# A gating kernel: odd pieces compressed by ScalarE and TensorE, gate steps in a row, first pieces spread from the parts

**Trace summary.** The page is one execution under the profiler, slowest core; times in us unless marked ns, Lnnn a source line. Parts: engine busy times, 40 slices in busy tenths (PEclk is TensorE's granted clock), DMA queues, the critical chain, the costliest instruction groups (busy, mean ns, idle before and its releaser), DMA issues.

```text
span 253.8 us, 2517 instructions; the slowest of 8 cores (241.4 to 253.8 us)
## 1 busy us (share of the span) xinstructions
PE 184.5 (73%) x876; PEld 70.9 (28%) x876; DVE 203.4 (80%) x275; ACT 126.8 (50%) x171; POOL 19.9 (8%) x24
## 2 busy tenths in 40 slices
PE   0085747765529789988987799879997878787760
PEld 0053323333313323322322233322322222222210
DVE  6364567867634788999999899976689999999991
ACT  2000000000001126966886569665887888888883
POOL 0000000000000001121321112130110000000000
PEclk9999797999968959997999799965579999999996
DMA  5986999999984393679999999741584766776688
GB/s 131 269 290 156 304 281 344 328 325 346 286 309 168 84 390 144 221 282 295 312 313 322 314 384 336 320 165 41 194 321 185 315 279 265 284 309 265 262 331 323
DMA packets 20040, 68.47 MB, mean 270 GB/s; under 512 B 1883, under 2 KB 2779, under 8 KB 20028
## 3 DMA queue, kind: packets, MB, share of 16 engines
q1 hardware_dynamic: 20028, 68.31, 77.7%
HBM read 33.96 MB, written 33.55 MB: 266 GB/s over the span
## 4 chain that ended last, share of the span: by engine, by line
DVE 40%; DMA 29%; PE 16%; SPq 8%; ACT 3%; issue 1%; POOL 0%; ACTq 0%; DVEq 0%
DMA ring<-x 25%; DVE ring L570 22%; DVE dcomp L554 10%; DVE bn L483 7%; PE ps_w L710 6%; PE ps_f L652 4%; DMA out<-ring 3%; SPq L267 2%; PE ps_s L697 2%; SPq L311 2%; ACT ring L428 1%; PE ps_h L680 1%; DMA stacked<-gates 1%; PE ps_h L675 1%; SPq L310 1%
## 5 line engine op out<-in xcount | busy, mean ns | idle before, releaser
L483 DVE BATCH_NORM_STATS2 bn<-ring 128x6 f32<-128x512 f32 x128 | 81.1, 689 | 24.3 <-DMA ring<-x 24.2
L710 PE MATMUL ps_w<-dcomp,wout 64*128 64x512 f32 x256 | 79.5, 696 | 14.8 <-DVE ring L570 14.6
L570 DVE SCALAR_TENSOR_TENSOR ring<-ring,mean,ps_w 128x1024 f32<-128x1024 f32 x63 | 80.0, 1271 | 5.5 <-PE ps_w L710 5.4
L428 ACT ACTIVATE ring<-ring,mean 128x1024 f32<-128x1024 f32 x63 | 72.2, 1149 | 16.3 <-DVE ring L570 16.2
L652 PE MATMUL ps_w<-ring,con 128*64 128x256 f32 x256 | 35.3, 429 | 31.5 <-DMA ring<-x 17.6
L652 PE MATMUL ps_f<-ring,con 128*64 128x256 f32 x256 | 39.0, 434 | 10.4 <-DMA ring<-x 10.4
L411 ACT ACTIVATE dcomp<-ps_s 128x512 f32<-128x512 f32 x64 | 37.2, 585 | 8.3 <-PE ps_s L697 8.2
L554 DVE SCALAR_TENSOR_TENSOR dcomp<-dcomp,con 128x512 f32<-128x512 f32 x49 | 36.2, 741 | 1.9 <-ACT dcomp L411 1.9
L385 ACT ACTIVATE square<-bn 128x128 bf16<-128x128 f32 x2 | 0.7, 371 | 65.7 <-DVE bn L483 65.7
L652 PEld LDWEIGHTS ps_w<-ring,con 128*64 128x64 f32 x256 | 19.3, 152 | 47.0 <-DMA ring<-x 22.3
L710 PEld LDWEIGHTS ps_w<-dcomp,wout 64*128 64x128 f32 x256 | 21.8, 199 | 33.9 <-issue 33.5
(11 more groups left out here) (43 smaller groups left out, 36.7 us busy)
## 6 DMA issues: line engine op xcount, KB each, us to landing
ring<-x SPq DMA_DIRECT2D x30, 1024.0 KB, 12.3
out<-ring SPq DMA_DIRECT2D x29, 1024.0 KB, 4.5
out<-ring SPq DMA_DIRECT2D x5, 512.0 KB, 3.4
ring<-x SPq DMA_DIRECT2D x4, 512.0 KB, 9.8
stacked<-zin SPq DMA_DIRECT2D x4, 128.0 KB, 2.9
out<-ring SPq DMA_DIRECT2D x2, 256.0 KB, 3.7
stacked<-gates SPq DMA_DIRECT2D x2, 128.0 KB, 3.0
sel<-selectors SPq DMA_DIRECT2D x1, 194.0 KB
```

The costliest lines, as they stand in the source:

```text
L428: nc.scalar.activation(xs, xs, ACT.Identity, bias=mean[:, b, 0:1]).then_inc(out_ready, 1)
L483: last = nc.vector.bn_stats(bn[:, row:row + 2].rearrange("p r m -> p (r m)"), ring[:, slot(b, i), k, 2 * j:2 * j + 2].rearrange("p r f -> ...
L570: nc.vector.scalar_tensor_tensor(out=xs, in0=xs, scalar=mean[:, b, 0:1], in1=ps_w[:, n], op0=ALU.subtract, op1=ALU.mult).then_inc(scaled, 1)
L710: last = nc.tensor.matmul(ps_w[:, n, k], wout[rows, b].rearrange("p c h -> p (c h)"), dcomp[rows, q % DEPTH, :], start=True, stop=True)
```

**Starting point.**

- time, median of 3: 256.86 us (256.4 to 258.05)
- the profiled execution: its time: 255.54 us
- its span, slowest core: 253.8 us
- spans of the 8 cores: 241.4 to 253.8 us
- busy: TensorE, VectorE, ScalarE, GpSimd: 184.5, 203.4, 126.8, 19.9 us
- transfers: 68.47 MB, mean 270 GB/s
- chain that ended last, by engine: VectorE 40%, DMA 29%, TensorE 16%, SyncE's queue 8%, ScalarE 3%

**Task.**

```python
z = gn(x)
zt = se(mean(z, axis=2))      # se: 64 -> 16, relu, 16 -> 64, sigmoid
zf = se(mean(z, axis=3))
s = einsum('bctf,oc->botf', zf[:, :, :, None] * zt[:, :, None, :], wf) + bf   # one channel
d = where(s > THRESHOLDS, s, 0)                                               # 23 channels
out = x + (einsum('bktf,ck->bctf', d, wf2) + bf2) * z
```

**Patch.** Odd pieces (`stepped`) take another way in both batches. ScalarE writes relu(s - threshold), then its sign as a 0/1 mask in bf16; TensorE adds to the gain matmuls three bf16 matmuls per block of the mask with threshold x weight, split into three bf16 parts (`wstep`), since s where s > t is relu(s - t) + t where s > t. GpSimd compresses nothing; ScalarE adds the mean to all pieces, as before. VectorE's compress of the even pieces reads `s` in PSUM. The pieces of the first two chunks of each batch are spread from the three parts directly, by four matmuls in place of one. The stacking transfers are issued by ScalarE. All weights and constants come packed in one load, which ScalarE's queue issues with the selectors; before, SyncE issued 17 small loads and one of constants between the first loads of x. A chunk is made of 8 neighbouring rows of a half, in place of two blocks of 4 rows that lie 64 rows apart. In the gate steps of batch 0 the statistics of batch 1 stand after the steps instead of between them.

```diff
-        x_v = x.rearrange("b c (h k i r) f -> b (c h) k i (r f)", h=HALVES, k=BLOCKS, i=CH)
-        out_v = out.rearrange("b c (h k i r) f -> b (c h) k i (r f)", h=HALVES, k=BLOCKS, i=CH)
+        out_by_act = sem("out_by_act")
+        out_by_pool = sem("out_by_pool")
+
+        x_v = x.rearrange("b c (h i k r) f -> b (c h) k i (r f)", h=HALVES, k=BLOCKS, i=CH)
+        out_v = out.rearrange("b c (h i k r) f -> b (c h) k i (r f)", h=HALVES, k=BLOCKS, i=CH)
...
+        def stepped(q):
+
+            return q % PIECES == 1
...
+                d = dcomp[:, q % DEPTH, :]
+                if stepped(q):
+
+                    nc.scalar.activation(d, ps_s[:, n], ACT.Relu, bias=neg_step).then_inc(copied, 1)
+                else:
+                    nc.scalar.activation(d, ps_s[:, n], ACT.Copy).then_inc(copied, 1)
+
+            def mark(b, i, n):
+                q = piece(b, i, n)
+                if not stepped(q):
+                    return
+
+                act.wait_ge(copied, q + 1)
+                nc.scalar.activation(mask[:, q % DEPTH, :], dcomp[:, q % DEPTH, :], ACT.Sign).then_inc(masked, 1)
...
+            act.dma_start(con[:, :], packed).then_inc(weights, 16)
+            act.dma_start(sel[:, :, :], selectors).then_inc(selectors_loaded, 16)
+            act.dma_start(sel_pair[:, :, :], pairs).then_inc(selectors_loaded, 16)
...
+                wv = wout[:, b].rearrange("p c h -> p (c h)")
+                hi, mid, lo = (wstep[:, b, j] for j in range(PARTS))
+                wrest = ps_h[:, P:2 * P]
                 dve.wait_ge(wout_done, WOUT * b + 1)
-                wv = wout[:, b].rearrange("p c h -> p (c h)")
-                nc.vector.tensor_scalar(wv, wv, one_share, None, ALU.add).then_inc(wout_done, 1)
+                nc.vector.tensor_scalar(hi, wv, step, None, ALU.mult).then_inc(wout_done, 1)
+                dve.wait_ge(wout_done, WOUT * b + 2)
+                nc.vector.scalar_tensor_tensor(out=wrest, in0=wv, scalar=step, in1=hi,
+                                               op0=ALU.mult, op1=ALU.subtract).then_inc(wout_done, 1)
+                dve.wait_ge(wout_done, WOUT * b + 3)
+                nc.vector.tensor_copy(mid, wrest).then_inc(wout_done, 1)
+                nc.vector.tensor_scalar(wv, wv, one_share, None, ALU.add)
+                dve.wait_ge(wout_done, WOUT * b + 4)
+                nc.vector.tensor_tensor(lo, wrest, mid, ALU.subtract).then_inc(wout_done, 1)
...
-                nc.vector.scalar_tensor_tensor(out=d, in0=d, scalar=thr, in1=d,
-                                               op0=ALU.is_gt, op1=ALU.mult).then_inc(compared["vector"], 1)
+                nc.vector.scalar_tensor_tensor(out=d, in0=ps_s[:, n], scalar=thr, in1=d,
+                                               op0=ALU.is_gt, op1=ALU.mult).then_inc(compared, 1)
...
+            relu(0)
+            weigh(0)
             stats(1, 0, 0)
-            relu(0)
-            stats(1, 0, 1)
-            weigh(0)
-            stats(1, 1, 0)
             rest(0)
             last_part(0)
-            stats(1, 1, 1)
-            stats(1, 2, 0)
+            stats(1, 0, 1)
             out_weights(0)
-            stats(1, 2, 1)
             for n in range(PIECES):
                 compress(0, 0, n)
-            stats(1, 3, 0)
+            for m in range(BLOCKS, BLOCKS * (EARLY - 1) + 1):
+                stats(1, *divmod(m, BLOCKS))
             taken = BLOCKS * (EARLY - 1) + 1
...
+                if i < DIRECT:
+
+                    for j in range(PARTS):
+                        pe.wait_ge(part_done[j], b + 1)
+                        nc.tensor.matmul(ps_s[:, n], sel_pair[:, PIECES * i + n], parts[j], start=j == 0, stop=False)
+                    nc.tensor.matmul(ps_s[:, n], sel[SK:SK + 1, 0], stacked[SK:SK + 1, 0, 0:BANK // F].rearrange("m c f -> m (c f)"),
+                                     start=False, stop=True).then_inc(s_done, 1)
+                    return
...
+                last = []
                 for k in range(BLOCKS):
                     rows = slice(k * KTILE, (k + 1) * KTILE)
-                    last = nc.tensor.matmul(ps_w[:, n, k], wout[rows, b].rearrange("p c h -> p (c h)"),
-                                            dcomp[rows, q % DEPTH, :], start=True, stop=True)
+                    last.append(nc.tensor.matmul(ps_w[:, n, k], wout[rows, b].rearrange("p c h -> p (c h)"),
+                                                 dcomp[rows, q % DEPTH, :], start=True, stop=not stepped(q)))
+                if stepped(q):
+                    for j in range(PARTS):
+                        for k in range(BLOCKS):
+                            rows = slice(k * KTILE, (k + 1) * KTILE)
+                            last[k] = nc.tensor.matmul(ps_w[:, n, k], wstep[rows, b, j], mask[rows, q % DEPTH, :],
+                                                       start=False, stop=j == PARTS - 1)
+                for k in range(BLOCKS):
                     if k == BLOCKS - 1 or is_end(b, i, n):
-                        last.then_inc(gain_done, 1)
+                        last[k].then_inc(gain_done, 1)
...
-            pe.wait_ge(weights, 16 * WEIGHT_DMAS)
             pe.wait_ge(prepared, 1)
             pe.wait_ge(ones_set, 1)
             group_sums(0)
+            squeeze(0)
+            excite(0)
+            whole(0)
             for n in range(PIECES):
                 stats(1, 0, n)
-            squeeze(0)
-            stats(1, 1, 0)
-            excite(0)
-            stats(1, 1, 1)
-            whole(0)
-            for n in range(PIECES):
-                stats(1, 2, n)
             spread_rstd(0)
-            stats(1, 3, 0)
-
-            pe.wait_ge(selectors_loaded, 16)
+
+            pe.wait_ge(selectors_loaded, 32)
             for n in range(PIECES):
                 spread_s(0, 0, n)
-            stats(1, 3, 1)
+            for i in range(1, EARLY):
+                for n in range(PIECES):
+                    stats(1, i, n)
             pe.wait_ge(wout_done, WOUT)
```

More of the change, by code:

```diff
@@ L55 @@
 DEPTH = 3
-UNTIL_STACK = 5
+DIRECT = 2
 PARTS = 3
@@ L64 @@
 SIDES = P // C
[L67 to L70, removed]
+GROUP_C, GROUP_F, FOLD = 0, P, 2 * P
+THR, NEG_STEP, STEP, ONE = (2 * P + C + j for j in range(4))
+W1H = ONE + 1
+W1F = W1H + HALVES * OC
+W2 = W1F + OC
+B1, B2, WFC = W2 + C, W2 + C + 1, W2 + C + 2
+WBASE = WFC + 1
+NPACK = WBASE + HALVES * C
 def shape_constants():
     p = np.arange(P)
-    consts = np.zeros((P, NCONST), np.float32)
+    consts = np.zeros((P, W1H), np.float32)
     consts[:, GROUP_C:GROUP_C + P] = (p[:, None] // GROUP == p[None, :] // GROUP) / NTOT
@@ L83, in shape_constants, with packed_weights @@
     consts[:, THR] = np.where(k < NTHR, thresholds[np.minimum(k, NTHR - 1)], -3e38)
-    consts[:, NEG_THR] = -consts[:, THR]
+    consts[:, STEP] = np.where(k < NTHR, consts[:, THR], 0.0)
+    consts[:, NEG_STEP] = -consts[:, STEP]
     consts[:, ONE] = (k == NTHR) / HALVES
     return consts
+def packed_weights(w1, b1, w2, b2, wf, bf, wf2, bf2):
+    packed = np.zeros((P, NPACK), np.float32)
+    packed[:, 0:W1H] = shape_constants()
+    w1t, wf2t = np.transpose(w1), np.transpose(wf2)
+    for h in range(HALVES):
+        packed[h:P:HALVES, W1H + h * OC:W1H + (h + 1) * OC] = w1t
+    for side in range(SIDES):
+        packed[side * C:(side + 1) * C, W1F:W1F + OC] = w1t
+    packed[0:OC, W2:W2 + C] = np.transpose(w2)
+    packed[0:OC, B1] = b1
+    packed[0:C, B2] = b2
+    packed[0:C, WFC] = wf[0]
+    packed[C, WFC] = bf[0]
+    for k in range(BLOCKS):
+        for h in range(HALVES):
+            row, col = (k * HALVES + h) * KROWS, WBASE + h * C
+            packed[row:row + NTHR, col:col + C] = wf2t
+            packed[row + NTHR, col:col + C] = bf2
+    return packed
 def row_selectors():
@@ L99, in row_selectors, with pair_selectors, build @@
     return pick.astype(mybir.dt.np(BF16))
-def build(nc, x, w1t, b1, w2t, b2, wf, bf, wf2t, bf2, consts, selectors, out):
+def pair_selectors():
+    m, p = np.arange(P), np.arange(P)
+    quarter, pair = m // KROWS, m % KROWS
+    place = quarter % BLOCKS * HALVES + quarter // BLOCKS
+    pick = ((pair[:, None, None] == np.arange(DIRECT * PIECES)[None, :, None])
+            & (place[:, None, None] == p[None, None, :] // KROWS) & (p % KROWS < NTHR))
+    return pick.astype(mybir.dt.np(BF16))
+def build(nc, x, packed, selectors, pairs, out):
     with ExitStack() as ctx:
@@ L123, in build @@
         sel = sb("sel", [SK + 1, SROWS, P], BF16)
[L124 to L128, removed]
+        sel_pair = sb("sel_pair", [P, DIRECT * PIECES, P], BF16)
+        con = sb("con", [P, NPACK])
+        w1h = con[:, W1H:W1F].rearrange("p (h o) -> p h o", h=HALVES)
+        w1f = con[:, W1F:W2]
+        w2 = con[0:OC, W2:W2 + C]
+        wbase = con[:, WBASE:NPACK].rearrange("p (h c) -> p h c", h=HALVES)
+        wstep = sb("wstep", [P, B, PARTS, P], BF16)
         wout = sb("wout", [P, B, C, HALVES])
-        vec = sb("vec", [C + 1, 3])
```

(97 more changed lines are left out.)

52 lines of the change are left out of this document (23 added, 29 removed).

**Predicted.** Bounds before: transfers until batch 0 is in, then the chain of small gate steps, then VectorE. Terms -7 + 1.5 + 3 + 1 = -1.5, and perhaps -1.5 more, gave about 254.0 us, range 246.5 to 261.5.

**After the run.** Slower: a run takes 1.9% more time than it did.

| | before | after |
|---|---|---|
| time, median | 256.81 us (256.4 to 258.05, 4 runs) | 261.53 us (260.82 to 262.31, 4 runs) |
| ratio, 95% interval | | 1.0192 (1.0126 to 1.0257) |
| span, slowest core | 253.8 us | 260.3 us |
| spans of the 8 cores | 241.4 to 253.8 us | 256.4 to 260.3 us |

In some executions, whatever the kernel, the cores of a die show a lower granted clock and the time is some per cent longer; the times and ratios of this document leave such executions out, but the profiled executions of before (die 0 at 0.906, die 1 at 0.937) and of the last experiment are of that kind.

What follows compares the result with a forecast made beforehand.

Steps and rivals of the forecast that it cites:

- everything up to the first scale: Head, from the start through loads and batch 0's gate steps to the first scale: about 7 us faster.
- ScalarE becomes batch 1's limit: Batch 1: ScalarE takes over as the limit from VectorE, 16 pairs at 3.8 us, 1 to 2 us slower.
- The gate steps without stacking and without statistics between them: Batch 0's gate steps: no stacking wait (3.05 us), no interleaved statistics, which now precede the first gain; about 2 us left.
- The loads: Start: closing the 156 GB/s gap 3.5 us, faster start perhaps 1.5, larger tables cost 1.5, 8 KB runs 1 to 2.
- The second gate: Second gate, TensorE at half clock: more bf16 matmuls and first spreads of four matmuls for one add about 3 us.
- The middle of batch 0: Middle of batch 0: TensorE's added work brings it level with VectorE, about 1 us lost.
- 1.5 us from a VectorE that no longer shares with GpSimd: VectorE, no stage named: perhaps 1.5 us faster because it no longer shares the work with GpSimd.
- The strongest other way: TensorE with its added matmuls falls behind throughout batch 0 and in the second gate, 262 us; no separate chance given.

Runs made afterwards that it cites:

- the last experiment: The kernel before, with only the load of the spread's selectors issued by ScalarE at the start instead of by SyncE later; 255.08 us, ratio to before 0.994.

**Why the prediction was wrong.**

It forecast 254.0 us, 2.9 faster, with 246.5 to 261.5 as the range. The kernel took 261.53 us, 4.7 slower. The main cause of the measured outcome is batch 1, where ScalarE and TensorE took over every second piece from VectorE: the pair of pieces went from 3.70 to 4.16 us, the stage from 57.7 to 64.5 us. With VectorE compressing all pieces of batch 1 again and nothing else undone, the kernel took 255.56 us beside 256.77 for the one before, and the stage 57.9. A second loss is nearly as large, the new order of batch 0's gate steps at 5.3 us, and a gain of that size that the forecast did not have, from batch 1's first chunk coming earlier, made up for it. No run undid both losses at once.

By stage, the forecast had everything up to the first scale 7 us faster, and in the mean over the cores it came out 1.3 slower (91.3 to 92.6 us; on the slowest core 95.0 to 92.4); it had batch 1 1 to 2 us slower, and it was 6.8.

- **ScalarE becomes batch 1's limit, 1 to 2 us slower.** This is the step behind the measured loss. The sum of ScalarE's work was right: the forecast had 3.6 to 3.9 us a pair, its starts add up to 3.77, and with only the sign put ahead of the add a pair took 3.80. But a sum of work is a limit only where the engine never waits. In the order chosen, ScalarE's add of the even piece waits for VectorE's scale, VectorE's scale stands behind its compress of the next piece, which waits for ScalarE's copy, and the sign stands between that add and the next copy: 0.61 + 0.67 + 1.31 + 1.05 + 0.52 = 4.16 us. That one reorder brought the stage to 59.7 us and the kernel to 258.15, so 4.9 us of the stage's 6.8 are the order, and 1.9 are left for the work.
- **The gate steps without stacking and without statistics between them, about 2 us left.** Wrong in sign. With the old order put back alone the gate stage took 21.2 us in place of 26.4 and the kernel 257.45 us beside 256.77 for the one before. TensorE ran the bare row at the 1.2 GHz level (granted clock 0.50 from 72 to 78 us, against 1.00 with the statistics between), which cost 2.6 us up to the spread of `s`, and the moved statistics cost 2.8 us more ahead of the first gain. Nor does the spread without the stacking transfer, 3.05 us on the chain of the trace before, show a gain: with it and the old order the stage took 21.2 us, and the kernel before, with its stacking, took 20.4 once its selectors were loaded at the start.
- **The loads, 3.5 us for the gap and 1.5 for the start, 1.5 back for the tables, 1 to 2 for 8 KB runs.** This came out as nothing: 64.6 us before and 66.2 after in the mean, 66.9 and 67.8 on the slowest. The hole of 156 GB/s was there, but the core beside it had none: from 13 to 26 us core 1 moved 221 GB/s while core 0, beside it, moved 322; after, they moved 338 and 335, and later, from 39 to 52 us, 301 and 288 where they had moved 332 and 339. Why the cores without a hole came to load later than before, 62.5 us before and 65.9 to 66.7 after, isn't shown. The packet size showed no gain: with 4 KB packets the loads took 65.3 us, in a single execution.
- **A term that was missing.** In the kernel before, TensorE waited 6.0 us for batch 1's first chunk, which the load of the 97 selector rows held back. With that load alone moved to the start the gate stage took 20.4 us against 26.8, so that this was worth 6.4 us there; with all of the new loads and the old order of steps it took 21.2. The changed order used the gain up, and it hid in the sum that the order cost that much.
- **The second gate, 3 us slower by the half clock price of 2.01 us.** In the mean it was 0.4 us, and the condition of the price was gone: seven of the eight cores kept TensorE's clock at 1.00 through the whole stage, and on the chain of the eighth the four fp32 gain matmuls took 1.52, 1.06 and 1.06 us. The mean hides two changes. Before, the core whose clock stayed at 1.00 through this stage took 22.9 us, and the four that ran 17.1 to 20.5 us of it at 0.50 took 27.0 to 28.0; after, the seven took 25.9 to 26.3. So at the full clock the stage is 3.1 us longer, and that the clock now stays up gave most of it back. The forecast's 3 us is near that by luck, since its price was for the half clock. With the old way of compressing in batch 1 the stage still took 25.8 us at the full clock, so batch 1's odd pieces are not the reason; which of the other changes is, and what keeps the clock up, no run shows.
- **The middle of batch 0, 1 us slower.** It was 1.9 in the mean. A chunk takes 5.46 us in the undisturbed stretches of both kernels, VectorE's pace, so the added matmuls are hidden there. The first two chunks, spread by four matmuls a piece, went from 5.0 and 6.7 to 6.2 and 7.1 us: 1.6 us together. The rest isn't resolved.
- **1.5 us from a VectorE that no longer shares with GpSimd.** The term had no row behind it, and it came out as nothing: scale took 1271 ns before and 1270 after, statistics 689 and 688.

The strongest other way that the prediction named was that TensorE, with its added matmuls, falls behind in batch 0 and in the second gate, with 262 us. The number is near and the largest loss lay elsewhere: in batch 1 TensorE was busy 17.08 of 20 us, and with the sign ahead of the add, the same matmuls at a faster pace, 18.41 of 20.

**What to carry to other kernels.**

When work moves from one engine to another, adding up each engine's work is only half: write both engines' orders side by side and walk the round of waits, once around; if it is longer than the fullest engine's sum, the order sets the pace, and a reorder is free (4.9 us here). This chain of small matmuls wasn't shortened by clearing out what filled its gaps, as the filler had fitted in the waits; the filler kept TensorE at the full clock, and it has to be done anyway (5.3 us here). And a small load can delay a large one behind it: look at what lands just after it, and at how many rows it has (97 here; no run tried another number). Compare stages at the same granted clock, too: a mean of 0.4 us hid a loss of 3.1.

**What the hardware showed that was not expected.**

- 97 rows of 2 KB, 194 KB in all, took 9.5 us (62.4 to 71.9) in the company of 1 MB chunks that came in at 2.5 us each afterwards.
- Statistics matmuls between the gate steps kept TensorE at the 2.4 GHz level through them; the mean granted clock of the whole kernel was 0.974 to 0.985 with the old gate order and 0.939 to 0.959 with the new.
- The same 194 KB, loaded at the start of the kernel before by ScalarE's queue, held up small loads that SyncE issued: one issue stood for 4.1 to 5.0 us on every core, and all eight cores moved 28 to 59 GB/s from 18 to 24 us.
- Closing a gap in one core's loads did not bring the slowest core's forward: core 1's reduction of batch 0 went from 66.7 to 64.4 us and core 0's from 62.5 to 66.7, and the slowest core's from 66.9 to 67.8.
